# The second low-rank down sum taken over the mixed product, and a new order of down, delta and fold products on TensorE

## The edit

The second low-rank sum runs over the mixed product (first plus second) and not over the second. The masks make up for it: with m1 and m2 the two masks and d = m2 - m1, the old sum m1·A(first) + m2·A(second) is m2·A(mixed) - d·A(first). So the second product is no longer split in parts, the mask difference is kept for two groups, and the add of the masked sums is a subtraction. On TensorE, `down` is cut in two halves around `delta` in every tile but the first of all, and `fold` stands ahead of both. Left out of the diff are counts of semaphores that go from 3 to 2 a tile, and the same subtraction after the last group.

```diff
...
-        mask_delta = local("mask_delta", [P, GT2])
-        parts = local("parts", [P, 2, 3, 2, GT2], F32R)
+        mask_delta = local("mask_delta", [P, 2, GT2])
+        parts = local("parts", [P, 2, 2, 2, GT2], F32R)
...
-                    pool.tensor_tensor(y_masked[:, 0, :], y_masked[:, 0, :], y_masked[:, 1, :], ALU.add).then_inc(y_summed, 1)
+                    pool.tensor_tensor(y_masked[:, 0, :], y_masked[:, 1, :], y_masked[:, 0, :], ALU.subtract).then_inc(y_summed, 1)
...
                     for k in range(2):
-                        pe.wait_ge(part_lo, 3 * u + k + 1)
+                        pe.wait_ge(part_lo, 2 * u + k + 1)
...
-                def down(n, j):
+                def down(n, j, begin=0, end=TT2):
                     u = HC * n + j
-                    if j == 0:
+                    if j == 0 and begin == 0:
...
-                    pe.wait_ge(part_lo, 3 * u + 3)
-                    for t in range(TT2):
+                    pe.wait_ge(part_lo, 2 * u + 2)
+                    for t in range(begin, end):
...
-                                            lambda a, c: parts[:, j % 2, 2, a, t * P:(t + 1) * P],
+                                            lambda a, c: parts[:, j % 2, 1, a, t * P:(t + 1) * P],
...
-                    last.then_inc(down_done, 1)
+                    if end == TT2:
+                        last.then_inc(down_done, 1)
...
                             down_low_rank(*before)
-                            if j == 1:
-
-                                delta(n, p, j)
-                                if not first:
-                                    fold(n - 1)
-                            down(*before)
+                            if j == 1 and not first:
+                                fold(n - 1)
+                            down(*before, 0, HALF)
+                            delta(n, p, j)
+                            down(*before, HALF, TT2)
...
-                        if j != 1:
+                        if j == 0 and first:
                             delta(n, p, j)
...
-                    need(act, z_masked, 4 * n)
-                    need(act, second_ready, n)
-                    act.activation(mask_delta[:, :], banks[1][:, :], ACT.Copy).then_inc(mask_copied, 1)
+                    act.activation(mask_delta[:, p, :], banks[1][:, :], ACT.Copy).then_inc(mask_copied, 1)
...
                         act.wait_ge(delta_done, u + 1)
-                        need(act, part_lo, 3 * u - 1)
+                    need(act, mix_done, u)
...
-                    act.activation(parts[rows, j % 2, k, HI, :], gated[rows, k, :] if k < 2 else mixed_sb[rows, 0, :],
+                    act.activation(parts[rows, j % 2, k, HI, :], (gated, mixed_sb)[k][rows, 0, :],
...
                         part_hi_of(n, j, 1)
-                        part_hi_of(n, j, 2)
...
-                        dve.tensor_tensor(y_masked[:, k, :], yb[k][:, :], mask_rows[:, p, k, :], ALU.mult).then_inc(y_read, 1)
+                        m = mask_delta[:, p, :] if k == 0 else mask_rows[:, p, 1, :]
+                        dve.tensor_tensor(y_masked[:, k, :], yb[k][:, :], m, ALU.mult).then_inc(y_read, 1)
...
                         part_lo_of(n, j, 1)
-                        part_lo_of(n, j, 2)
...
```

More of the change, by code:

```diff
@@ L1095, in second_mask @@
                     need(pool, y_read, 2 * n - 2)
-                    pool.tensor_tensor(mask_rows[:, p, 1, :], mask_rows[:, p, 0, :], mask_delta[:, :],
+                    pool.tensor_tensor(mask_rows[:, p, 1, :], mask_rows[:, p, 0, :], mask_delta[:, p, :],
                                        ALU.add).then_inc(second_ready, 1)
@@ L1310, in silu @@
                         act.wait_ge(base_done, u + 1)
-                        need(act, mix_done, u)
-                        need(act, part_lo, 3 * u - 2)
+                        need(act, part_lo, 2 * u - 1)
                     else:
                         act.wait_ge(delta_done, u + 1)
-                        need(act, part_lo, 3 * u - 1)
+                    need(act, mix_done, u)
                     act.activation(gated[rows_of(j), k, :], sums(j)[0], ACT.Silu).then_inc(silu_done, 1)
@@ L1319, in part_hi_of @@
                     u = HC * n + j
-                    if k < 2:
-                        act.wait_ge(scale_done, 2 * u + k + 1)
+                    if k == 0:
+                        act.wait_ge(scale_done, 2 * u + 1)
                     else:
@@ L1387, in mask_z @@
                     for which in range(2):
-                        m = mask_rows[:, p, 0, :] if which == 0 else mask_delta[:, :]
+                        m = mask_rows[:, p, 0, :] if which == 0 else mask_delta[:, p, :]
                         bank = pair[0][1] if k == 1 and isinstance(n, int) and n == 0 else z_bank
@@ L1417, in mix @@
                     dve.wait_ge(scale_done, 2 * u + 2)
-                    need(dve, part_hi, 3 * u)
-                    need(dve, part_lo, 3 * u)
+                    need(dve, part_hi, 2 * u)
+                    need(dve, part_lo, 2 * u)
                     rows = rows_of(j)
@@ L1424, in part_lo_of @@
                     u = HC * n + j
-                    dve.wait_ge(part_hi, 3 * u + k + 1)
+                    dve.wait_ge(part_hi, 2 * u + k + 1)
                     rows = rows_of(j)
-                    lo_part(lo_place(j, k), gated[rows, k, :] if k < 2 else mixed_sb[rows, 0, :],
+                    lo_part(lo_place(j, k), (gated, mixed_sb)[k][rows, 0, :],
                             parts[rows, j % 2, k, HI, :]).then_inc(part_lo, 1)
@@ L1556, in _ @@
                 dve.wait_ge(y_read, 2 * NG2)
-                dve.tensor_tensor(y_masked[:, 0, :], y_masked[:, 0, :], y_masked[:, 1, :], ALU.add).then_inc(y_summed, 1)
+                dve.tensor_tensor(y_masked[:, 0, :], y_masked[:, 1, :], y_masked[:, 0, :], ALU.subtract).then_inc(y_summed, 1)
                 y_lo_of(NG2 - 1)
```

## The program it belongs to

```python
base_up = xt @ w_up.T
base_gate = xt @ w_gate.T
for e in range(NUM_EXPERTS):
    c = jnp.sum(jnp.where(sf == e, wf, 0.0), axis=1)
    lo_up = LORA_ALPHA * (xt @ up_A[e].T @ up_B[e].T)
    lo_gate = LORA_ALPHA * (xt @ gate_A[e].T @ gate_B[e].T)
    h_e = jax.nn.silu(base_up + lo_up) * (base_gate + lo_gate)
    ch = c[:, None] * h_e
    mixed_h = mixed_h + ch
    lora_down = lora_down + LORA_ALPHA * (ch @ down_A[e].T @ down_B[e].T)
out = mixed_h @ w_down.T + lora_down
```

## Baseline

| what | before |
|---|---|
| median of 3 runs | 1219.99 us |
| profiled execution, its time | 1220.71 us |
| its span | 1218.9 us |
| mean granted TensorE clock | 0.988 |
| PE busy, whole span | 1177.7 us (97%) |
| PE / DVE / ACT busy, stretch 850 to 900 us | 48.93 / 40.80 / 22.10 us of 50 |
| ACT `part_hi_of` (L1326), one | 633 ns, 144 of them |
| DVE `part_lo_of` (L1374), one | 698 ns, 144 of them |
| DVE `scale` (L1412), `mix` (L1421), one, stretch 850 to 1100 us | 746 ns, 693 ns |

### One profiled run, no edit

How to read it: one execution, slowest core, us unless ns; L and a number is a source line. 1 busy time by engine, 2 the same in 40 slices (tenths; PEclk the granted TensorE clock), 3 DMA queues, 4 the chain that set the end, 5 groups by cost and what they waited for, 6 DMA issues and landing times. The chain is left out here.

```text
span 1218.9 us, 24616 instructions
## 1 busy us (share of the span) xinstructions
PE 1177.7 (97%) x8389; PEld 1093.6 (90%) x8389; DVE 893.3 (73%) x2638; ACT 665.4 (55%) x1857; POOL 86.2 (7%) x111
## 2 busy tenths in 40 slices
PE   6999999999999999999999998899999999999995
PEld 6999999999999999999999997788888888888874
DVE  5686676676676676676676887678878787888877
ACT  5765665665665665665665665444444444444432
POOL 3000000000000000000000000110120111010000
PEclk9999999999999999999999999799999999999998
DMA  5131101101101101101101002000101001010001
GB/s 170 39 124 36 34 0 34 34 0 34 34 0 34 34 0 34 34 0 34 34 0 35 26 10 87 1 18 18 35 18 36 28 26 50 17 35 18 18 18 35
DMA packets 35259, 38.89 MB, mean 32 GB/s; under 512 B 2064, under 2 KB 30864, under 8 KB 35216
## 3 DMA queue, kind: packets, MB, share of 16 engines
q1 hardware_dynamic: 35216, 38.35, 9.7%
HBM read 25.76 MB, written 12.58 MB: 31 GB/s over the span
## 5 line engine op out<-in xcount | busy, mean ns | idle before, releaser
L601 ACT ACTIVATE attn_prob<-attn_neg_s,attn_neg_max 128x128 f32<-128x128 f32 x512 | 198.7, 390 | 117.7 <-DVE attn_neg_max L746 117.7
L83 PE MATMUL bank<-attn_xt,split_area 128*128 128x256 f32 x1920 | 245.4, 283 | 9.4 <-DVE split_area L722 7.8
L83 PEld LDWEIGHTS bank<-attn_xt,split_area 128*128 128x128 f32 x1920 | 232.5, 190 | 9.9 <-issue 9.7
L83 PE MATMUL bank<-attn_wo_sb,attn_o_sb 128*128 128x256 f32 x1536 | 192.7, 281 | 0.0
L83 PEld LDWEIGHTS bank<-attn_wo_sb,attn_o_sb 128*128 128x128 f32 x1536 | 184.2, 188 | 0.1
L1326 ACT ACTIVATE ffn_parts<-raw 128x512 fp32r<-128x512 f32 (+1 forms) x144 | 91.1, 633 | 165.1 <-DVE raw L1412 160.5
L722 DVE TENSOR_TENSOR turned<-bank,turned 128x512 fp32r<-128x512 f32 x128 | 82.5, 686 | 99.2 <-ACT turned L587 99.1
L587 ACT ACTIVATE turned<-bank 128x512 fp32r<-128x512 f32 x128 | 69.8, 595 | 131.2 <-PE bank L478 131.0
L467 PE MATMUL bank<-attn_kt,attn_q_sb 128*128 128x128 f32 x1024 | 126.6, 277 | 0.7 <-ACT attn_q_sb L609 0.7
L467 PEld LDWEIGHTS bank<-attn_kt,attn_q_sb 128*128 128x128 f32 x1024 | 120.9, 194 | 1.0 <-ACT attn_q_sb L609 0.9
L1374 DVE TENSOR_TENSOR ffn_parts<-raw,ffn_parts 128x512 fp32r<-128x512 f32 (+1 forms) x144 | 100.4, 698 | 20.8 <-ACT ffn_parts L1326 19.2
(11 more groups left out here) (157 smaller groups left out, 1791.4 us busy)
## 6 DMA issues: line engine op xcount, KB each, us to landing
attn_xt_raw<-x_t SPq DMA_DIRECT2D x16, 256.0 KB, 2.8
attn_x_res<-x SPq DMA_DIRECT2D x16, 256.0 KB, 2.9
x_dram<-x_cur SPq DMA_DIRECT2D x16, 256.0 KB, 3.0
x1t_dram<-x1t_cur SPq DMA_DIRECT2D x16, 256.0 KB, 2.1
x1t_in<-x1t_dram SPq DMA_DIRECT2D x8, 512.0 KB, 3.8
ffn_x_res<-x_dram SPq DMA_DIRECT2D x8, 512.0 KB, 3.9
out<-ffn_summed SPq DMA_DIRECT2D x7, 512.0 KB, 3.2
raw<-wq SPq DMA_DIRECT2D x4, 512.0 KB, 8.9
```

Source lines behind the costliest of these rows:

```text
L83: last = eng.matmul(out, stationary(a, c), moving(b, c), start=start and m == 0, stop=stop and m == n - 1, skip_group_check=True)
L601: last = act.activation(out, src, ACT.Exp, bias=neg_max[:, n:n + 1], scale=-1.0, accum_out=row_sum[:, n:n + 1])
```

## On the chip

The edit hardly moved the run time (-0.27%).

| what | before | after |
|---|---|---|
| median of 12 runs each | 1220.67 us | 1218.15 us (1214.98 to 1220.45) |
| ratio | | 0.9973, 95% interval 0.9964 to 0.9983 |
| measured again beside other kernels | 1220.36 us | 1216.41 us; ratio 0.997, 0.9956 to 0.9985 |
| profiled execution: span | 1218.9 us | 1216.3 us |
| start of the expert phase in it (first bf16 transposes of tile 1, group 0) | 780.45 us | 782.09 us |

What follows compares the result with a forecast made beforehand. The prediction took TensorE to set the expert phase's pace, so only its waits could give time back: 3.5 us in seven groups plus some 0.7 and 0.4 in the tail, 4.6 us, giving 1215.4 us, range 1211.5 to 1218.8.

Steps and rivals of the forecast that it cites:

- the products are as many as before and only TensorE's waits can give time back: Expert phase: TensorE sets the pace; its waits were 6.0 us for tile 1's first gate, 1.4 output add, 3.1 tail.
- the 48 copies and 48 subtractions fewer give nothing: Expert phase: the dropped copies (0.63 us each) and subtractions (0.70) run on engines with idle time; alone they shorten nothing.
- The gain in tile 1: Tile 1 of seven groups: waits of 1.15 us become about 0.65, half a microsecond a group, 3.5 us in all.
- The sum: Whole kernel: seven groups' 3.5 us plus the tail's some 0.7 and perhaps 0.4 give 4.6 us.
- The end of the program: Last group's last tile: delta half a down product earlier, some 0.7 us; a shorter wait, perhaps 0.4 us.
- The strongest way to the other side: Mixed parts late by 0.65 us in two more tiles of seven groups: 9 us, about 1224.5 us; slower by over 0.2%: 0.07.
- The forecast total: Whole kernel: 1215.4 us, range 1211.5 to 1218.8; chance of faster by over 0.2% 0.75.

## Afterwards

### Why the prediction was right, and which of its steps were not

The main cause: TensorE sets the pace of the expert phase, and once a group, in tile 1, it stood still ahead of delta (the products that add the difference to the second expert) until VectorE had made the first gate. With fold (the product of the group's summed low-rank parts) moved into that gap the distance from group to group fell from 54.93 to 54.37 us. The order alone, with the old algebra and all of VectorE's work, gave 54.38 us and 0.9952 of the time; the algebra alone in the old order gave 54.89 us and 1.0005. Of the order, fold ahead of delta without the cut of down (the products with `w_down`) gave 54.40 us, the cut without fold ahead 54.90.

- That the products are as many as before and only TensorE's waits can give time back: right, as shown by the order alone and the algebra alone.
- That the 48 copies and 48 subtractions fewer give nothing: right. VectorE lost 22.6 us of work between 800 and 1190 us (314.56 to 291.94), and its waits for ScalarE's copies grew from 17.8 to 49.2 us. The mixed product can only be copied when it is summed, where before VectorE split the second product while ScalarE copied the mixed one.
- The gain in tile 1, put at half a microsecond (waits of 1.15 us become 0.65): the order of events was right, the count of the waits was not, on either side. TensorE's four products there need 5.62 us when nothing waits (low-rank 1.36, delta 1.38, fold 1.44, down 1.44, as distances between starts). Before they took 7.40, so 1.78 us were lost. The 1.15 are the waits that the trace states, 0.94 and 0.21 us. The record of a 128x512 matmul is 0.39 us long, while in an unbroken stream the next one starts after 0.23. Each wait is counted from the end of such a record, so it leaves out a part of the gap, and the first matmuls behind the gap are spaced wider: delta's first three took 0.80 us before its second three started, in the stream 0.70. The Trainium skill, Perfetto Trace Analysis, section "Tensor Engine Instruction (MATMUL, LD_WEIGHTS)", says that the profiler estimates the end of a matmul from the instruction's size and does not observe it; records that overlap like these fit that. For after, the prediction describes two waits, some 0.65 us for the mixed parts and half a microsecond for the output add (fold ends at 946.0, down starts at 946.5), and its sum has only the first. In the version whose tile 0 keeps down whole ahead of delta, which is what these times describe, both came: tile 1 took 6.82 us, so 1.20 us were lost. From 1.78 to 1.20 is 0.58 us: both sides were short by nearly the same, and that the difference came out right was luck.
- The cut of down in tile 0 was not in the sum at all. This was the step that failed outright. The tile whose down is done there is the half-empty last one, and half of its down is 0.48 us. Delta now arrives before the gate, states a wait of 0.24 us, and tile 0 takes 3.75 us and not 3.25. What the runs showed: the half microsecond comes back in tile 1. Delta, and with it the sum of the two products, is that much earlier for tile 1's low-rank product (1.27 us ahead of it, not 0.77), and tile 1 takes 6.31 us with this cut and 6.82 without. With down whole in tile 0 alone the distance was 54.38 us, with the cut 54.37. That the omitted cost did no harm was luck as well.
- The sum came out at 4.24 us in the expert phase (438.45 to 434.21) for a forecast of 4.6: the first distance grew by 0.38 us, since it has the cut in tile 0 and no fold yet to move, the next five fell by 0.56 on average, and 1.82 us came from the stretch behind the last mark, the end of the program included.
- The end of the program, put at 0.7 us for the earlier delta and 0.4 for a shorter wait: this term was too large. From the last group's last whole low-rank product to its fold it takes 11.87 us and took 12.43, a gain of 0.56. The wait in it, 3.08 us, became 3.02. With the order alone the stretch takes 11.29, with the algebra alone 13.35: the order gives the 1.1 us of the forecast, and the algebra takes 0.58 back; behind the last delta the sum, copy and subtraction of the mixed product stand in line.
- The strongest way to the other side, late mixed parts in further tiles: it came in one tile only, the last of the last group, with a wait of 0.86 us when the algebra was run in the old order; the cut takes most of it away.
- The forecast total, 1215.4 us, was 4.6 us below the 1219.99 of before; the measured medians differ by 2.5 and 4.0 us (1220.67 to 1218.15, 1220.36 to 1216.41). The runs do not settle the rest; what they show is that the stretch ahead of the expert phase, which the change does not touch, took from 776.15 to 782.96 us in thirteen traces.

Why the distance of 54.4 us did not fall further while down followed fold directly is shown by putting delta between the two, with down whole in tile 0: 53.99 us with the new algebra, 53.86 with the old. The same kernel with delta behind fold and half of down in tile 1 had 54.38. Down must wait for the output add, and that waits for VectorE's gate and scale of the same tile; delta fills the gap. With the old algebra and this order the kernel took 0.9932 of the time of before.

### What to carry to other kernels

Where one engine is busy 98% of a stage, look at the few places at which it waits in every round, and ask which product in its queue needs least of the engine that is late; moving one product ahead was worth all that was gained in the rounds here, and taking 7% of the late engine's work away nothing, since a copy on another engine took the place of the work in the chain. Measure a wait as the distance between starts less the distance in an unbroken stream, not as the idle time that the trace states (1.78 us against 1.15). And when an order is changed in all rounds alike, go through the rounds that are not alike: a half-sized tile covers half the time. Follow what moves there into the next tile too: half a microsecond lost in tile 0 came back in tile 1.

### What the runs showed of the hardware that was not expected

TensorE's clock differed between executions in a stretch with the same instructions. Busy time of TensorE and granted clock (last columns: clock, DMA share, GB/s) from 740 to 750 us, in the first trace of the changed kernel:

```profile
740.00:750.00 10.00, 9.28 (x53) 0.66 0.19 58
```

and in its second:

```profile
740.00:750.00 10.00, 9.19 (x77) 1.00 0.26 80
```

In both, TensorE had two gaps of 0.81 us just before, at the end of the attention phase. Twelve 128x256 matmuls then took 2.76 us in the first trace and 1.67 in the second:

```profile
740.72 2.76 PE L83 MATMUL bank<-turned,attn_v_sb 128*128 128x256 f32 x12 [0.81 <-DVE turned L722]
```

```profile
741.74 1.67 PE L83 MATMUL bank<-turned,attn_v_sb 128*128 128x256 f32 x12 [0.81 <-DVE turned L722]
```

The granted clock fell to 1.2 GHz for some microseconds in one and stayed at 2.4 GHz in the other. Such a fall was in eight of thirteen traces, with both orders and both algebras. With it the stretch ahead of the expert phase took 778.84 to 782.96 us, without it 776.15 to 780.45. So it is a part of why the total of one kernel spreads over more than 5 us (1214.98 to 1220.45). The Trainium skill, TensorE: Matmul & The Clock Gate, section "What's actually happening", says that activity releases a throttled clock and that an idle array falls back to half rate; the two levels agree. Why equal gaps end differently no run here shows.

In the kernel before, VectorE's `scale` of the second product in tile 0 took 1.29 us (940.39 to 941.68) where the same operation takes 0.69 elsewhere, in every group but the first, and in each of these seven GpSimd's add of the two masked sums ran beside it (here from 939.85 to 941.15); the first group has no such add.

```profile
939.85 1.30 POOL L1106 TENSOR_TENSOR ffn_y_masked<-ffn_y_masked 128x512 f32<-128x512 f32 x1 [16.70 <-DVE ffn_y_masked L1435]
...
940.39 1.29 DVE L1412 TENSOR_TENSOR raw<-raw 128x512 f32<-128x512 f32 x1
```

The Trainium skill, SBUF — State Buffer, section "SBUF: two separate sides", says that a GpSimd operation that reads SBUF and a VectorE operation with two SBUF inputs exclude each other for a whole instruction. The trace agrees in kind. The delay of 0.6 us is in VectorE's chain ahead of tile 1's gate. No run here moved that add.
